# Smaller weight loads with a fixed number under way, query weights summed by k block, biases behind the scales

### Which function is being tuned?

```python
xn = layernorm(x)                                  # x: [2048, 512], 256 rows per core
q = xn @ Wq + bq                                   # 512 columns, summed over 4 heads each
k = xn @ Wk + bk; v = xn @ Wv + bv                 # 128 columns each
attn = softmax(q . k / sqrt(16))                   # per token, 16 x 16
a = attn . v                                       # each of 128 columns repeated 4 times
g = xn @ (w1 * w1_scale).T; u = xn @ (w3 * w3_scale).T   # 512 -> 1792, a scale per 128 x 128
y = (silu(g) * u) @ (w2 * w2_scale).T              # 1792 -> 512
out = x + a + y
```

### What does the change do?

Gate and up weights come in loads of their own, 256 KB each, and a load is issued only when an earlier one has landed; keys, values and query weights are cut into loads of 256 KB as well, and block 1's down weights come behind the first of them. The query weights are summed and rounded by k block. In steps 4 to 12 the gate and up scaling stands ahead of the attention's piece of the step; from step 9 on it is for block n+2 instead of n+3 (step 8 has none), and VectorE, no longer ScalarE, scales block 8's down weights in step 8. The biases are loaded behind the scales, twice, into cleared rows. The weights lie in DRAM as first_gate, first_up, gu_all and dn_all.

```diff
     assert TILES == 2 and T <= BANK and DH == P and DH * REP == E == BANK and TILES * 2 * DH <= BANK
-    assert NBLK * SCALES <= BANK and NBLK == 14 and biases.shape == (BIAS_LO + REP, QKV)
+    assert NBLK * SCALES <= BANK and NBLK == 14 and biases.shape == (REP, QKV)
+
+    EXP_STEP = 8
 
 
     STEADY = 4
-    SCALE_AT = {n: [n + 3] for n in range(4, NBLK - 3)}
+    SCALE_AT = {n: [n + 3] for n in range(4, EXP_STEP)} | {n: [n + 2] for n in range(EXP_STEP + 1, NBLK - 2)}
     SPLIT_AT = {n: [n + 2] for n in range(4, NBLK - 2)}
     DN_AT = {n: [n - 1] for n in range(4, NBLK - 3)} | {NBLK - 3: [NBLK - 4, NBLK - 3], NBLK - 2: [NBLK - 2, LAST]}
-    DN_SCALED_BY_ACT = range(2, NBLK)
+    DN_SCALED_BY_DVE = [0, 1, EXP_STEP]
 
     DOWN_AT = {n: [n - 2] for n in range(2, NBLK)}
-    EXP_STEP = 8
 
...
         def _(sp):
-            def load_gate_up(n):
-                sp.dma_start(w_raw[:, n, GATE:UP + 1], w_all[n, :, GATE:UP + 1]).then_inc(gu_in[n], 16)
+
+
+            def load_gate(n):
+                sp.dma_start(w_raw[:, n, GATE], gu_all[n - 1, :, GATE] if n else first_gate).then_inc(gate_in[n], 16)
+
+            def load_up(n):
+                sp.dma_start(w_raw[:, n, UP], gu_all[n - 1, :, UP] if n else first_up).then_inc(up_in[n], 16)
 
             def load_down(n):
-                sp.dma_start(w_raw[:, n, DOWN], w_all[n, :, DOWN]).then_inc(dn_in[n], 16)
+                sp.dma_start(w_raw[:, n, DOWN], dn_all[n]).then_inc(dn_in[n], 16)
+
+            def load_keys_values(half):
+                sp.dma_start(wkv[:, KB_HALVES[half]], wkv_all[:, KB_HALVES[half]]).then_inc(kv_in[half], 16)
+
+            def load_queries(kb):
+                sp.dma_start(wq_raw[:, kb], wq[:, kb]).then_inc(q_in[kb], 16)
 
             for t in range(TILES):
                 sp.dma_start(acc[:, t], x_tiles[t]).then_inc(x_in[t], 16)
-            sp.dma_start(w_raw[:, 0, GATE], w_all[0, :, GATE]).then_inc(gu_in[0], 16)
-            sp.dma_start(w_raw[:, 0, UP], w_all[0, :, UP]).then_inc(up0_in, 16)
-            load_gate_up(1)
-            load_gate_up(2)
+            load_gate(0)
+            load_up(0)
+            load_gate(1)
+            sp.wait_ge(gate_in[0], 16)
+            load_up(1)
+            sp.wait_ge(up_in[0], 16)
+            load_gate(2)
+            sp.wait_ge(gate_in[1], 16)
+            load_up(2)
+            sp.wait_ge(up_in[1], 16)
             load_down(0)
-            load_gate_up(3)
+            sp.wait_ge(gate_in[2], 16)
+            load_gate(3)
+            sp.wait_ge(up_in[2], 16)
+            load_up(3)
+            sp.wait_ge(dn_in[0], 16)
+            for half in range(2):
+                load_keys_values(half)
+            load_queries(0)
             load_down(1)
-            sp.dma_start(wkv[:], wkv_all).then_inc(wkv_in, 16)
-            sp.dma_start(wq_raw[:], wq).then_inc(wq_in, 16)
-            for n in range(4, NBLK):
-                load_gate_up(n)
+            for kb in range(1, KB):
+                load_queries(kb)
+            sp.wait_ge(q_in[0], 16)
+            load_gate(4)
+            sp.wait_ge(q_in[1], 16)
+            load_up(4)
+            sp.wait_ge(q_in[2], 16)
+            load_down(2)
+            sp.wait_ge(q_in[3], 16)
+            load_gate(5)
+            sp.wait_ge(gate_in[4], 16)
+            load_up(5)
+            sp.wait_ge(up_in[4], 16)
+            load_down(3)
+            for n in range(6, NBLK):
+                sp.wait_ge(dn_in[n - 4], 16)
+                load_gate(n)
+                sp.wait_ge(gate_in[n - 1], 16)
+                load_up(n)
+                sp.wait_ge(up_in[n - 1], 16)
                 load_down(n - 2)
+            sp.wait_ge(dn_in[LAST - 3], 16)
             load_down(LAST - 1)
+            sp.wait_ge(gate_in[LAST], 16)
             load_down(LAST)
...
                         pe.wait_ge(wkv_hi_done, 1)
-                        pe.wait_ge(wq_hi_done, 1)
+                    if i < KB and kb % (KB // 2) == 0:
+                        pe.wait_ge(wq_hi_done, kb // (KB // 2) + 1)
                     if i == 2 * KB:
...
             def key_value_weights_hi():
-                act.wait_ge(wkv_in, 16)
+                act.wait_ge(kv_in[0], 16)
+                act.wait_ge(kv_in[1], 16)
                 nc.scalar.copy(wqkv_hi[:, :, 0:2], wkv[:]).then_inc(wkv_hi_done, 1)
 
             def query_weights_hi():
-                act.wait_ge(wq_summed, 1)
-                nc.scalar.copy(wqkv_hi[:, :, 2], wq_sum[:]).then_inc(wq_hi_done, 1)
+                for half in range(2):
+                    kbs = KB_HALVES[half]
+                    act.wait_ge(wq_summed, kbs.stop)
+                    nc.scalar.copy(wqkv_hi[:, kbs, 2], wq_sum[:, kbs]).then_inc(wq_hi_done, 1)
 
...
             def down_hi(n):
-                if n in DN_SCALED_BY_ACT:
-                    act.wait_ge(dn_scaled_act, upto(DN_SCALED_BY_ACT, n))
+                if n not in DN_SCALED_BY_DVE:
+                    act.wait_ge(dn_scaled_act, n + 1 - upto(DN_SCALED_BY_DVE, n))
                 else:
-                    act.wait_ge(dn_scaled_dve, n + 1)
+                    act.wait_ge(dn_scaled_dve, upto(DN_SCALED_BY_DVE, n))
                 if n >= DN_RING:
...
 
-            act.dma_start(bias_raw[:], biases).then_inc(bias_in, 16)
             act.wait_ge(row_cleared, 1)
             act.dma_start(scale_row[0:1, :], scales).then_inc(scales_in, 16)
+            act.wait_ge(bias_cleared, 1)
+            for row in (0, BIAS_LO):
+                act.dma_start(bias_raw[row:row + REP], biases).then_inc(bias_in, 16)
             act.wait_ge(eps_set, 1)
...
             nc.gpsimd.memset(scale_row[:], 0.0).then_inc(row_cleared, 1)
+            nc.gpsimd.memset(bias_raw[:], 0.0).then_inc(bias_cleared, 1)
             nc.gpsimd.memset(eps[:], EPS).then_inc(eps_set, 1)
...
                 if m == GATE:
-                    dve.wait_ge(gu_in[n], 16)
-                elif n == 0:
-                    dve.wait_ge(up0_in, 16)
+                    dve.wait_ge(gate_in[n], 16)
+                else:
+                    dve.wait_ge(up_in[n], 16)
                 if n == 0 and m == GATE:
...
             def scale_gate_up(n):
-                dve.wait_ge(gu_in[n], 16)
+                dve.wait_ge(gate_in[n], 16)
+                dve.wait_ge(up_in[n], 16)
                 w = w_raw[:, n, GATE:UP + 1].rearrange("p m (kb n) -> p (m kb) n", kb=KB)
...
 
-            def sum_query_weights():
-                dve.wait_ge(wq_in, 16)
-                nc.vector.tensor_reduce(wq_sum[:], wq_raw[:].rearrange("p kb (n r) -> p kb n r", r=REP), AX.X,
+            def sum_query_weights(kb):
+                dve.wait_ge(q_in[kb], 16)
+                nc.vector.tensor_reduce(wq_sum[:, kb], wq_raw[:, kb].rearrange("p (n r) -> p n r", r=REP), AX.X,
                                         ALU.add).then_inc(wq_summed, 1)
 
             def query_weights_lo():
-                dve.wait_ge(wq_hi_done, 1)
+                dve.wait_ge(wq_hi_done, 2)
                 nc.vector.tensor_tensor(wqkv_lo[:, :, 2], wq_sum[:], wqkv_hi[:, :, 2].bitcast(F32), ALU.subtract
...
             hidden_lo(1)
+            sum_query_weights(0)
             hidden_product(2)
             hidden_lo(2)
-            sum_query_weights()
+            for kb in range(1, KB):
+                sum_query_weights(kb)
             query_weights_lo()
...
                 hidden_product(n)
+                for later in SCALE_AT.get(n, []):
+                    scale_gate_up(later)
                 for piece in after_step.get(n, []):
                     piece()
-                for later in SCALE_AT.get(n, []):
-                    scale_gate_up(later)
+                if n == EXP_STEP:
+                    scale_down(n)
             hidden_lo(LAST)
...
     inter, dim = w1.shape
-    w_all = np.stack([rows_first(w1), rows_first(w3), w2.T.reshape(inter // P, P, dim)], axis=2)
+    gate_rows, up_rows = rows_first(w1), rows_first(w3)
     scales = np.concatenate([np.asarray(L0_ffn_w1_scale), np.asarray(L0_ffn_w3_scale),
                              np.asarray(L0_ffn_w2_scale).T], axis=1)
     bq, bk, bv = (np.asarray(b).reshape(-1) for b in (L0_attn_bq, L0_attn_bk, L0_attn_bv))
     kv = bk.size
-    biases = np.zeros((32 + bq.size // kv, 3 * kv), np.float32)
-    for first in (0, 32):
-        biases[first, :2 * kv] = np.concatenate([bk, bv])
-        biases[first:first + bq.size // kv, 2 * kv:] = bq.reshape(kv, -1).T
+    biases = np.zeros((bq.size // kv, 3 * kv), np.float32)
+    biases[0, :2 * kv] = np.concatenate([bk, bv])
+    biases[:, 2 * kv:] = bq.reshape(kv, -1).T
     shared = {
         "scales": scales.reshape(1, -1), "biases": biases, "wq": k_blocks(L0_attn_Wq), "wkv_all": np.stack([k_blocks(L0_attn_Wk), k_blocks(L0_attn_Wv)], axis=2),
-        "w_all": w_all,
+        "first_gate": gate_rows[0], "first_up": up_rows[0], "gu_all": np.stack([gate_rows[1:], up_rows[1:]], axis=2),
+        "dn_all": w2.T.reshape(inter // P, P, dim),
     }
```

(18 more changed lines are left out.)

### What did one profiled run look like?

One profiled execution on the slowest core, in us unless ns is written; L12 is line 12 of the kernel. 1 busy time (PEld: TensorE's weight loads), 2 busy tenths in 40 slices (PEclk: granted clock), 3 DMA queues, 4 the chain that ended last, 5 costly groups with the idle time before them and its releaser, 6 DMA issues.

```text
span 79.5 us, 1387 instructions; the slowest of 8 cores (78.5 to 79.5 us)
## 1 busy us (share of the span) xinstructions
PE 72.8 (92%) x476; PEld 64.0 (81%) x476; DVE 63.9 (80%) x84; ACT 56.4 (71%) x126; POOL 58.2 (73%) x44
## 2 busy tenths in 40 slices
PE   3993599999999999999999999999899999999960
PEld 1340479999998799999998989898797989889850
DVE  1058999972769990999999999699899997699570
ACT  1614799988131299979879695999999899994100
POOL 5070096999998069999797979729689998999300
PEclk9999999999999999999999999999999999999999
DMA  0979999999999999999999300000000000000025
GB/s 0 283 129 280 340 302 305 345 342 321 337 350 366 329 333 345 338 354 341 329 224 233 122 0 0 0 0 8 0 0 0 0 0 0 0 0 0 8 85 178
DMA packets 5240, 13.77 MB, mean 173 GB/s; under 512 B 589, under 2 KB 882, under 8 KB 5106
## 3 DMA queue, kind: packets, MB, share of 16 engines
q1 hardware_dynamic: 5184, 13.63, 54.2%
q10 hardware_dynamic: 50, 0.06, 0.3%
HBM read 13.16 MB, written 0.52 MB: 172 GB/s over the span
## 4 chain that ended last, share of the span: by engine, by line
PE 58%; ACT 15%; POOL 9%; DMA 6%; issue 4%; DVE 3%; SPq 0%; ACTq 0%
PE ps_g L283 17%; PE ps_u L283 14%; PE ps_y L298 14%; ACT w_raw L394 6%; POOL gu_lo L479 6%; DMA acc<-x 6%; POOL dn_lo L484 3%; PE ps_g L244 3%; PE ps_kv L244 3%; PE ps_g L268 2%; PE ps_u L268 2%; ACT dn_hi L404 2%; ACT L419 2%; ACT L467 2%; ACT h_hi L425 1%
## 5 line engine op out<-in xcount | busy, mean ns | idle before, releaser
L479 POOL TENSOR_TENSOR gu_lo<-w_raw,gu_hi 128x1024 fp32r<-128x1024 f32 x10 | 24.6, 2460 | 2.8 <-ACT gu_hi L387 2.8
L484 POOL TENSOR_TENSOR dn_lo<-w_raw,dn_hi 128x512 fp32r<-128x512 f32 x14 | 19.2, 1372 | 5.1 <-ACT dn_hi L404 5.1
L394 ACT ACTIVATE w_raw<-w_raw,scale 128x128 f32<-128x128 f32 x48 | 15.4, 398 | 0.0
L387 ACT CAST gu_hi<-w_raw 128x1024 fp32r<-128x1024 f32 x10 | 10.4, 1045 | 3.2 <-DVE w_raw L586 3.2
L586 DVE TENSOR_TENSOR w_raw<-w_raw,ps_scale 128x1024 f32<-128x1024 f32 x10 | 12.0, 1209 | 0.0
L298 PE MATMUL ps_y<-dn_hi,h_hi 128*128 128x512 f32 x26 | 10.3, 395 | 0.0
L298 PE MATMUL ps_y<-dn_hi,h_lo 128*128 128x512 f32 x26 | 10.3, 395 | 0.0
L298 PE MATMUL ps_y<-dn_lo,h_hi 128*128 128x512 f32 x26 | 10.1, 390 | 0.0
L511 POOL TENSOR_TENSOR gu_lo<-w_raw,gu_hi 128x512 fp32r<-128x512 f32 x7 | 8.9, 1295 | 0.6 <-ACT gu_hi L381 0.6
L283 PE MATMUL ps_g<-xT_hi,gu_lo 128*128 128x256 f32 x52 | 8.7, 290 | 0.5 <-POOL gu_lo L479 0.4
L404 ACT CAST dn_hi<-w_raw 128x512 fp32r<-128x512 f32 x14 | 8.7, 622 | 0.4
(11 more groups left out here) (120 smaller groups left out, 141.2 us busy)
## 6 DMA issues: line engine op xcount, KB each, us to landing
w_raw<-w_all SPq DMA_DIRECT2D x13, 512.0 KB, 14.9
w_raw<-w_all SPq DMA_DIRECT2D x16, 256.0 KB, 14.6
wq_raw<-wq SPq DMA_DIRECT2D x1, 1024.0 KB, 13.3
acc<-x SPq DMA_DIRECT2D x2, 256.0 KB, 4.2
wkv<-wkv_all SPq DMA_DIRECT2D x1, 512.0 KB, 11.0
out<-acc SPq DMA_DIRECT2D x1, 256.0 KB, 2.1
out<-acc SPq DMA_DIRECT2D x2, 128.0 KB, 1.9
bias_raw<-biases ACTq DMA_DIRECT2D x1, 54.0 KB
```

The lines of the kernel that those rows point to most:

```text
L387: nc.scalar.copy(gu_hi[:, n % GU_RING], w_raw[:, n, GATE:UP + 1]).then_inc(gu_hi_done, 1)
L394: last = nc.scalar.mul(w, w, scale[:, n, s:s + 1])
L479: nc.gpsimd.tensor_tensor(gu_lo[:, n % GU_RING], w_raw[:, n, GATE:UP + 1], gu_hi[:, n % GU_RING].bitcast(F32), ALU.subtract).then_inc(gu_l ...
L484: nc.gpsimd.tensor_tensor(dn_lo[:, n % DN_RING], w_raw[:, n, DOWN], dn_hi[:, n % DN_RING].bitcast(F32), ALU.subtract).then_inc(dn_lo_done, 1)
```

### How fast was the old version?

| what | value |
|---|---|
| median of 3 runs | 81.56 us (81.14 to 81.95) |
| the profiled execution's own time | 81.63 us |
| span of the profiled (slowest) core 5 | 79.5 us |
| spans of cores 0 to 7 | 79.4, 78.5, 78.9, 78.6, 78.5, 79.5, 78.6, 79.3 us |
| busy: PE, DVE, POOL, ACT | 72.8, 63.9, 58.2, 56.4 us |
| data rate, 20 to 25 us; 40 to 45 us; 45 to 60 us | 351; 213; 2 GB/s |
| L182 acc<-x, two loads of 256 KB | 4.2 us to landing |
| L176 and L179 w_raw<-w_all, 512 KB and 256 KB | 14.9 and 14.6 us to landing |
| L191 wq_raw<-wq, 1024 KB | 13.3 us to landing |

### Faster or slower?

New time over old: 1.0779, so slower.

| | before | changed |
|---|---|---|
| median | 81.62 us (81.14 to 81.95) | 88.16 us (87.5 to 89.25) |
| ratio, 95% interval | | 1.0779 (1.0687 to 1.0870) |
| profiled execution's own time | 81.63 us | 87.50 us |
| span of the slowest core | 79.5 us (core 5) | 85.4 us (core 6) |

The change makes the kernel 6.5 us slower. Times of experiments are given beside the kernel before on the same chip; the last five ran on two other chips, which granted TensorE about 0.85 of its clock in the kernel before (87.0 and 86.9 us), and where the cores of most executions of a kernel differed in their clocks no ratio is given and all its executions are compared.

What follows compares the result with a forecast made beforehand. TensorE was taken to bound the kernel. Start -0.2, loads 0, query weights -0.2 and end +0.5 us sum to +0.1 us on 81.56, about 81.7 us, range 80.4 to 82.9 us.

Steps and rivals of the forecast that it cites:

- the step that failed: Second effect, the loads: three loads of 256 KB under way give about 260 GB/s; block 1's late down weights cost 0.
- The three-load picture: Loads: at the first x load's latency, three loads of 256 KB under way give about 260 GB/s.
- Room: Loads: TensorE has 4 us of room behind VectorE's use of block 1's down weights, so their delay was given 0.
- the later loads always stay ahead: Loads after block 1's down weights: they stay ahead of their use; no cost was given.
- The start: First effect: two x loads gate the start; with 54 KB of biases gone from the front, -0.2 us.
- the first five loads: Start: the first five loads of SyncE's queue stay as they are; only the biases leave the front.
- The query sums: Third effect: one long sum becomes four, one in earlier idle time, so block 4's gu_lo comes earlier: -0.2 us.
- The end: Fourth effect: scaling block n+2 makes ScalarE wait for VectorE; the last gu_lo, near 71.1 us, stalls TensorE: +0.5 us.
- a way to worse: End: the exponential waits for the subtraction now behind a scaling, 0.6 us more, with late block 2 weights.
- late block 2 weights: Loads: block 2's weights arriving late, named beside the exponential's 0.6 us as part of a slower outcome; no size given.

Runs made afterwards that it cites:

- the last five: Only the cut loads left, 87.43 us; six loads under way, 87.40 and again 87.04; the changed kernel again, 91.49; cut loads reading runs of DRAM, 87.08.
- the cut loads alone: The changed kernel without waits ahead of loads and with biases and scaling schedule as before: 87.43 us beside 87.02, ratio 1.0041.

### Why was the prediction wrong?

The prediction was 81.7 us with a range of 80.4 to 82.9 us; the kernel took 88.16 us.

**The main cause is the waits that limit the loads under way, and the step that failed is the one that priced them at nothing.** The prediction took the latency of a load from one row: an x load on a fast core was in use 3.04 us after its issue, with almost nothing else in the queue. It made 260 GB/s of three loads, set that against 280 to 345 GB/s in the page's slices (they go up to 366), and expected block 1's down weights near 17 us or later, at no cost. With all eight cores loading, a load of 256 KB took a median of 4.2 to 4.8 us to land, the rate on the slowest core was 204 to 212 GB/s up to 35 us instead of 316 to 339, and those weights were in use at 21.96 to 23.84 us. Without the waits between the loads, and nothing else changed, the kernel took 83.89 us instead of 88.16: 4.3 of the 6.5 us. With six loads under way instead of three or four it took 87.04 us (86.83 to 88.01) where the changed kernel took 91.49 us (89.85 to 92.83) on the same chip, so it is the number and not the waiting. The Trainium skill, page "DMA: Bandwidth & Descriptors", section "Latency and other measured facts", gives HBM's access latency as 0.2 us on average and 2 us at high load; the growth from 3.04 us for a first load to 4.2 us and more under load agrees in direction, and no run here took the parts of it separately.

**The limit works through the time of issue.** The three-load picture doesn't hold in the stretch that loses most. From 6 to 15 us, with mostly three under way, the core got 206 GB/s instead of 316, and by 14 us it is behind; it then issues seven loads with no wait between them, block 1's down weights fourth of them at 15.44 us, against 9.06 us on a core of the kernel without waits. With up to seven under way they took another 8.4 us.

**Room was counted for the wrong instruction.** The prediction saw that TensorE needed block 1's down product 4 us later and took the delay as free. But the scaling of these weights stands in VectorE's queue ahead of block 1's hidden product and h_lo, which free the PSUM bank for block 3's up product. One late load held VectorE for 5.94 us, TensorE for 1.96 us, and then TensorE's granted clock was lower: 0.66 of full speed from 25 to 30 us on this core. From block 1's gate product to the first query product that made 15.14 us of 11.40, of which 1.61 us lie behind the fall of the clock. Loading the down weights first gave 88.07 us, as the query weights were then late. Nor did the later loads always stay ahead, as the prediction had it: in another execution of the changed kernel one core's VectorE waited 2.5 and 2.6 us for gate and up weights near 32 and 36 us, and TensorE 1.86 us at 40 us.

**The start: whether x came earlier isn't settled, and nothing was won.** Taking the biases from the head was expected to give 0.2 us. The last core to get x had it at 5.48 us instead of 5.98, but in another execution of the same kernel, on another chip, at 6.06 us. Besides, the first five loads were not left as they are: the fifth brings 256 KB instead of 512, and the sixth comes only at 7.39 us. The transposes of the slowest core began 0.25 us later than before. The biases were in GpSimd's hands at 6.47 us instead of 4.29, so GpSimd's 0.98 us on them fell into the layer norm, and a VectorE instruction of 0.16 us took 0.91 us, ending with GpSimd's. The Trainium skill, page "SBUF — State Buffer", section "SBUF: two separate sides", says of the port pair that VectorE and GpSimd share that it is an exclusive lock held for the whole instruction, where the VectorE instruction has two inputs in SBUF and GpSimd's reads SBUF; by that rule the trace agrees. With the biases put back (and no waits ahead of loads) the stretch was gone on every core and the time the same, 83.94 against 83.89 us: on the slowest core late weights took the gain away.

**The query sums gave nothing.** 0.2 us was expected from block 4's gu_lo. In the kernel without waits, on core 1 whose weights were in time, block 4's gate product to block 8's took 17.30 us, against 17.26 us before on core 5. On the slowest core of the changed kernel it was 17.04 us, likely because the queries were so late that the other engines had caught up; no run tested that.

**The end: mechanism right, and one term left out.** It was predicted that ScalarE would wait for VectorE's scaling and the last gu_lo stall the last gate product: +0.5 us. From that gate product to the last down product the slowest core took 0.53 us more (7.84 instead of 7.31 us), with a wait of 0.66 us for gu_lo. Another 0.49 us lie between block 8's and the last gate product. There the exponential comes 0.6 us later behind its subtraction, which the prediction named as a way to worse and left out of its sum; that it is what costs the 0.49 us is read from the order of the instructions and wasn't tested alone. With the old scaling schedule put back (and no waits ahead of loads) the stretch from block 8 on was 29.53 us, as before, and the kernel took 83.21 instead of 83.89 us.

**The range had no room for late loads.** Of the 1.2 us between 81.7 and its upper end of 82.9 us only the exponential's 0.6 us had a price; "late block 2 weights" stood there without one.

**What is left is about 1.3 us** (83.21 against 81.87 us), with no waits and the old schedule, and the biases still late. The cut key, value and query loads read 2 KB pieces out of longer rows; with these weights laid out so that each load is one run of DRAM, the rate from 15 to 20 us was 298 to 336 GB/s by core instead of 188 to 334, and block 1's down weights came by 18.52 us on every core instead of by 20.16 us. That this is all of the 1.3 us wasn't shown: the run fell on a chip where TensorE had 0.85 of its clock, and there it took 1.0022 times the time of the kernel before.

### What carries over to other kernels?

Before limiting the loads under way, divide their bytes by the time to landing when all cores load and that many are under way, not by that of the first load, and compare with what the open queue moves: here four loads in 4.8 us are 218 GB/s against 339. Then follow the lost bytes to the time at which each later load can be issued. When TensorE has to wait, look at the granted clock behind the wait as well: here it cost nearly as much as the wait itself (1.6 us behind 1.96). Count the room of a load at the instruction that waits for it first, and everything behind it in that engine's queue, not at the product that uses the data in the end. When a small job of GpSimd is moved, look at which VectorE instructions it will now run beside.

### What did the runs show of the hardware that was not expected?

- A VectorE instruction on 128 x 2 elements took 0.91 instead of 0.16 us beside a GpSimd subtraction of 0.98 us, and one on 128 x 512 elements 2.36 instead of 1.41 us beside a gu_lo of 2.42 us. They ended 0.02 and 0.55 us after GpSimd's, and the 1.41 us were no undisturbed time either: there the instruction ended 0.55 us after a dn_lo of 1.29 us.
- Reading the key, value and query weights as 2 KB pieces of 4 and 8 KB rows, on eight cores at once, gave 188 to 334 GB/s from 15 to 20 us; the same bytes in the same loads out of runs of 256 KB gave 298 to 336 GB/s. Gate and up weights, also 2 KB pieces of 4 KB rows, were two of three loads where the cores had 316 to 336 GB/s.
- Idle time of TensorE was followed by a granted clock of half speed on some cores and not on others: after 2.04 us on core 6 yes, after 1.98 us on core 5 of the kernel before no.
- More loads under way moved more bytes and landed later: a median of 3.5 us with three on core 6, of 4.2 to 4.8 us with mostly four (192 to 244 GB/s from 25 to 35 us), 5.7 to 5.9 us with six (255 to 297 GB/s).
- One chip granted 0.85 of TensorE's clock on average for the kernel before and took 87.0 instead of 81.9 us for it, and there the cut loads alone cost 0.4%, where at the full clock, with the late biases, 1.5% was left. On another, cores 0 and 1 had 1.000 and cores 2 and 3 0.851 in one execution.
